# Two-layer attention kernel: nine of 64 copies of transposed shares moved from VectorE to ScalarE

## The chip, the cores and the metric

One core of one Trainium2 chip. The metric is the time of one execution on the device in microseconds, median of several runs. The profile is one further execution of the same program.

## The reference

Two transformer decoder layers over `x` of 2 batches x 512 tokens x 128 features, 16 heads of 8 features. Each layer has self attention, cross attention with a context of 77 tokens, and a feed-forward part. The change touches the self attention of the first layer, which is quantised:

```python
def _fq(x, delta, zp, n_bits):
    xi = _round_ste(x / delta) + zp
    xq = jnp.clip(xi, 0.0, 2.0 ** n_bits - 1.0)
    return (xq - zp) * delta
...
sim = jnp.einsum('bhid,bhjd->bhij', _fq(q, dq, 128.0, 8), _fq(k, dk, 128.0, 8)) * SCALE
attn = jax.nn.softmax(sim, axis=-1)
out = jnp.einsum('bhij,bhjd->bhid', _fq(attn, dw, 0.0, 8), _fq(v, dv, 128.0, 8))
out = out.transpose(0, 2, 1, 3).reshape(b, n, D)
return out @ wo + bo
```

So each of 2 x 16 heads has a 512x512 matrix of shares, rounded to integers and held at 255 from above, times the integer values.

## The kernel before

Everything lies in SBUF and the order of work is written out by hand, one queue for each engine, with semaphores between them. The first layer's self attention goes over 32 heads i (batch 0, then 1), each in two halves j of 256 queries; u = 2i + j counts the 64 units. For a unit:

- TensorE makes two 128x512 score matmuls into PSUM banks 2j and 2j+1 (`scores`, L957), which must be free of the head before (`a_exp`).
- VectorE takes the row maximum of both (`row_max`, L1497).
- ScalarE makes two exponentials with their row sums (`exps`, L607).
- VectorE takes the reciprocals of the sums (`row_rec`, L1504), ScalarE scales them (`scaled`, L599).
- GpSimd multiplies by them and adds 1024 into fp16, so that the integer share stands in the low bits (`quantise`, L437, two instructions).
- TensorE transposes the eight 128x128 blocks into bank 4+j as fp16 (`transposes`, L970).
- VectorE copies the bank to SBUF as bf16, less 1024 and at most 255 (`evacuate`, L1510, 128x1024). The copied tile is `pT[:, j]`.
- TensorE multiplies by the values: 2 x 4 matmuls with 8 columns each (`pv`, L982).

The units are staggered. TensorE's queue, in iteration u, has `scores(u)`, `transposes(u-4)`, `pv(u-5)`, and then what `prepare(u)` and a few `if u ==` lines place there: batch 1's projections (L868 is that of its values, at u = 14), the context, and the glue to the next stage. VectorE's queue, for head i (`step`, L1512):

```python
def step(i, full=True):
    row_max(i, 0)
    row_rec(i - 1, 1)
    if full:
        evacuate(i - 2, 0)
    row_max(i, 1)
    row_rec(i, 0)
    if full:
        evacuate(i - 2, 1)
```

Heads 1 to 15 are written out with other work between the steps (quantisation of batch 1, the context's integers with L1427 and L1431 after head 12, biases); heads 16 to 31 run in loops of the engine (`steps`, L1548). ScalarE's queue, for head i (`exp_head`, L610), is `exps(i, 0)`, `scaled(i-1, 1)`, `exps(i, 1)`, `scaled(i, 0)`, with conversions between heads (`integers`, L558), in loops from head 16 on (`exp_scores`, L617). GpSimd's queue is `quantise` for all units in loops, with two block masks of the context's keys in between (`block_diagonal`, L457: after head 15 and after head 17).

The cross attention of this layer already copies some of its transposed shares on ScalarE as 255 less the share (L670), with `above` = 1024 + 255, negated values `v2n` and one product with a tile `top` of 255 added.

Of the kernel before, what the change touches and what calls it, by code (L numbers as in the profile page):

```python
# [24 lines left out]
BF16 = mybir.dt.bfloat16  # L25
FP16 = mybir.dt.float16
ALU = mybir.AluOpType
# [3 lines left out]
P = 128  # L31
# [29 lines left out]
FILL = 3  # L61
FILL_WAIT = 10
FILL_UNIT = 0
GH = 4

LN_NAMES = ["L0_xattn_ln1_g", "L0_xattn_ln1_b", "L0_xattn_ln2_g", "L0_xattn_ln2_b", "L0_xattn_ln3_g", "L0_xattn_ln3_b",
# [13 lines left out]
def build(nc, ins, out):  # L80
    ctx = ExitStack()
    with ctx:
        def sb(name, shape, dt=F32):
            return ctx.enter_context(nc.sbuf_tensor(name, shape, dt))

        def sem(name):
            return ctx.enter_context(nc.semaphore(name))
# [63 lines left out]
        k2bd = sb("k2bd", [P, B, G4, M], BF16)  # L151
        v2i = sb("v2i", [M, B, P], BF16)
        v2n = sb("v2n", [M, B, P], BF16)
        top = sb("top", [M, P], BF16)
        kT1 = sb("kT1", [P, B * M])
        k1bd = sb("k1bd", [P, B, G4, M])
        v1x = sb("v1x", [M, B * H * VE + 32])
# [67 lines left out]
        x_scores, x_max, x_sub, x_exp, x_chain, x_norm, x_16, x_T0, x_T1, x_pv = (sem("x_" + n) for n in  # L225
            ["scores", "max", "sub", "exp", "chain", "norm", "16", "T0", "T1", "pv"])
        x_evac0, x_evac1, c_top, c_neg = (sem(n) for n in ["x_evac0", "x_evac1", "c_top", "c_neg"])
        y_scores, y_max, y_sub, y_exp, y_T, y_evac, y_pv, y_ox, y_oT, y_rec, y_norm = (sem("y_" + n) for n in
            ["scores", "max", "sub", "exp", "T", "evac", "pv", "ox", "oT", "rec", "norm"])

# [21 lines left out]
        def feat(b):  # L252
            return slice(N * b, N * b + N)
# [138 lines left out]
        def _(pool):  # L392
# [62 lines left out]
            def block_diagonal(src, dst):  # L455
                for b in range(B):
                    pool.tensor_tensor(dst[:, b], src[:, b * M:(b + 1) * M].unsqueeze(1).to_broadcast([P, G4, M]),  # L457
                                       headmask4[:].unsqueeze(2).to_broadcast([P, G4, M]), ALU.mult).then_inc(c_bd, 1)
# [5 lines left out]
            def quantise_heads(first, last):  # L464
                with pool.Fori(first, last) as k:
                    for r in range(2):
                        for j in range(2):
                            quantise(2 * k + r, r, j)

            quantise_heads(1, 8)  # L470
            pool.wait_ge(k_head4, 1)
            pool.wait_ge(q_int, 7)
            block_diagonal(k2T, k2bd)
            quantise_heads(8, 9)
            pool.wait_ge(c_kv1, 3)
            block_diagonal(kT1, k1bd)
# [60 lines left out]
        def _(act):  # L537
# [72 lines left out]
            def exp_head(i, r):  # L610
                exps(i, r, 0)
                if not (isinstance(i, int) and i == 0):
                    scaled(i - 1, 1)
                exps(i, r, 1)
                scaled(i, 0)

            def exp_scores(first, last):  # L617
                with act.Fori(first, last) as k:
                    for r in range(2):
                        exp_head(2 * k + r, r)  # L620

            for i in range(H):
                exp_head(i, i % 2)
                if i == 1:
                    norm_out(1)
                if i == 4:
                    key_part(0, 1)
                if i == 6:
                    key_part(1, 1)
                if i == 7:  # L630
                    integers(5, qi[:, feat(1)])
                if i == 9:
                    integers(6, vi[:, feat(1)])
                if i == 10:
                    context_copy()
                if i == 12:
                    integers(7, k2T[:], width=B * M)
                    act.wait_ge(qclip, 8)
                    nc.scalar.activation(v2n[:].rearrange("m b n -> m (b n)"), qt2[0:M, 0:B * P], ACT.Copy,
                                         bias=RND, scale=-1.0).then_inc(c_neg, 1)  # L640
                    integers(8, v2i[:].rearrange("m b n -> m (b n)"), rows=M, width=B * P)
                if i == 15:
                    kv1_copies()
# [208 lines left out]
        def _(pe):  # L852
# [90 lines left out]
            def scores(u):  # L943
# [9 lines left out]
                for q in range(2):  # L953
                    if u >= 2:
# [2 lines left out]
                    mm(ps[:, 2 * j + q, :], q4[:, b, t, at:at + P], k_z[:, b, t, g, :],  # L957
                       start=True, stop=True).then_inc(a_scores, 1)

            def transposes(u):  # L960
                i, j = u // 2, u % 2
                if u >= 2:
                    pe.wait_ge(a_evac, u - 1)
                for _ in range(FILL_UNIT):
                    mm(ps[:, 4 + j, :], vi[:, 0:P], vi[:, feat(0)], start=True, stop=True)
                pe.wait_ge(a_quant, u + 1)
                for q in range(2):
                    for k in range(NB):
                        at = (q * NB + k) * P
                        t = pe.transpose(bank16(4 + j)[:, at:at + P], p16[:, i % 2, j, q, k * P:(k + 1) * P],  # L970
                                         ident16[:])
                t.then_inc(a_T, 1)

            def pv(u):
                i, j = u // 2, u % 2
                b, h = i // H, i % H
                pe.wait_ge(a_evac, u + 1)
                for q in range(2):
                    for k in range(NB):
                        at = (2 * j + q) * P + h * DH  # L980
                        w = (NB * b + k) * P + h * DH
                        t = mm(ps[:, 6 + b, at:at + DH], pT[:, j, q, k, :], vi[:, w:w + DH],  # L982
                               start=(k == 0), stop=(k == NB - 1))
                t.then_inc(a_pv, 1)

            pe.wait_ge(i_place, 6)
# [35 lines left out]
            def cross_pv(v):  # L1022
                b = v // NB
                row = (v % NB) * P
                if v == 0:
                    pe.wait_ge(c_top, 2)
                    pe.wait_ge(c_neg, 1)
                for half, made in enumerate((x_evac0, x_evac1)):
                    if half == HV // 8:
                        mm(ps[:, 6 + b, row + HV * DH:row + P], top[:], v2i[:, b, HV * DH:P], start=True, stop=False)  # L1030
                    pe.wait_ge(made, v + 1)
                    for h in range(8 * half, 8 * half + 8):
                        at = row + h * DH
                        vals = v2n if h >= HV else v2i
                        t = mm(ps[:, 6 + b, at:at + DH], xpT[:, h * P:(h + 1) * P],
                               vals[:, b, h * DH:(h + 1) * DH], start=(h < HV), stop=(h < HV or h == H - 1))
                t.then_inc(x_pv, 1)
# [32 lines left out]
                    pe.wait_ge(q_int, 9)  # L1070
                    cross_scores(0)
            out_T(1)
            pe.wait_ge(a_evac, UNITS)
            for v in range(1, B * NB + 1):
                if v == NB:
                    pe.wait_ge(q_int, 10)
# [306 lines left out]
        def _(dve):  # L1383
# [128 lines left out]
# [4 lines that stand above are left out]
                    evacuate(i - 2, 0)  # L1516
                row_max(i, 1)
                row_rec(i, 0)
                if full:
                    evacuate(i - 2, 1)  # L1520

            row_max(0, 0)
# [23 lines left out]
                    add_bias(1, BIASES[0], 2, 2)  # L1546

            def steps(first, last):  # L1548
                with dve.Fori(first, last) as i:
                    step(i)  # L1550

            def output0(b, stage):
# [274 lines left out]
```

## Time and profile before

| | us |
|---|---|
| median of 3 runs | 444.74 (444.54 to 445.65) |
| the profiled execution | 443.75 |
| its span, first to last instruction | 442.0 |
| first layer's self attention, about | 20 to 165 of the span |

Mean granted TensorE clock 0.90 of full speed. In the rows below a timeline row gives the start, the duration, the engine, the line of the kernel and the tiles; instructions of one line that follow each other are one row with their count; in brackets stands the engine's idle time ahead of it and who ended it. A row of a group gives busy time, mean ns of one, and the idle time ahead. PE is TensorE, DVE VectorE, ACT ScalarE, POOL GpSimd, PEld TensorE's weight loads, which overlap PE.

### The profile page before, as it was taken

What the parts mean: (1) busy time and instruction counts of PE and PEld (TensorE: products, weight loads), DVE (VectorE), ACT (ScalarE), POOL (GpSimd) and SP (SyncE); (2) the same over time, 40 slices, a digit from 0 to 9 for tenths busy, and PEclk for the clock granted to TensorE, in tenths of its full rate; (3) what the DMA queues carried; (4) which work ended last, traced back from release to release, by engine and by line L of the source; (5) the groups of instructions that cost most, each with busy time, mean ns of one, the idle gap of its engine ahead of it and who ended that gap; (6) DMA issues with size and microseconds to landing.
All of it is one profiled execution on the core that took longest, in us unless ns stands there. A gap on an engine that the chain in (4) does not pass through costs nothing.

```text
span 442.0 us, 8955 instructions
## 1 busy us (share of the span) xinstructions
PE 331.0 (75%) x3104; PEld 207.5 (47%) x3138; DVE 319.2 (72%) x599; ACT 256.3 (58%) x571; POOL 160.8 (36%) x249
## 2 busy tenths in 40 slices
PE   2677767677756762535798988789989997898796
PEld 2244545544534451324665643344434434566564
DVE  4798999899999968989737569887730309465440
ACT  2486788698967832546651530035678864777332
POOL 4056567578766661334501332003234430000000
PEclk9898899889989865755589999999999999999799
DMA  6418532000000009970000167600000000000001
GB/s 199 134 48 244 189 94 30 0 2 1 1 2 0 2 15 274 280 197 6 1 2 1 45 168 217 190 10 0 2 11 1 0 2 1 0 1 3 0 1 47
DMA packets 24730, 26.79 MB, mean 61 GB/s; under 512 B 1436, under 2 KB 24142, under 8 KB 24398
## 3 DMA queue, kind: packets, MB, share of 16 engines
q1 hardware_dynamic: 24676, 26.28, 21.1%
q8 instruction: 25, 0.41, 0.4%
q14 instruction: 13, 0.11, 0.1%
q10 hardware_dynamic: 16, 0.00, 0.0%
HBM read 9.43 MB, written 3.77 MB: 30 GB/s over the span
## 4 chain that ended last, share of the span: by engine, by line
PE 38%; DVE 31%; issue 12%; ACT 11%; POOL 4%; DVEq 1%; DMA 1%; POOLq 0%; ACTq 0%
DVE nmax L1497 8%; PE ps L1116 3%; DVE share L1510 3%; PE ps L1227 3%; DVE nm L1668 3%; DVE xmax L1588 3%; PE ps L864 3%; PE ps L1213 3%; ACT arena L607 3%; PE ps L1192 2%; PE ps L1019 2%; PE ps L1364 2%; PE ps L890 2%; PE ps L1306 2%; POOL arena L487 2%
## 5 line engine op out<-in xcount | busy, mean ns | idle before, releaser
L437 POOL TENSOR_SCALAR share<-arena,prec 128x512 f16<-128x512 f32 x128 | 89.7, 701 | 57.6 <-ACT prec L599 51.5
L607 ACT ACTIVATE arena<-ps,nmax 128x512 f32<-128x512 f32 x128 | 86.8, 684 | 31.2 <-DVE nmax L1497 31.0
L1497 DVE TENSOR_REDUCE nmax<-ps 128x2 f32<-128x1024 f32 x64 | 77.7, 1215 | 5.1 <-PE ps L957 4.8
L957 PE MATMUL ps<-k_st,q_st 128*128 128x512 bf16 x108 | 42.6, 418 | 15.2 <-ACT arena L607 13.0
L524 POOL TENSOR_SCALAR_AFFINE_SELECT arena<-arena 128x256 f32<-128x256 f32 x64 | 24.5, 407 | 67.7 <-ACT arena L753 67.7
L424 POOL TENSOR_TENSOR rstd<-vareps,neghalf 128x4 f32<-128x4 f32 x12 | 12.1, 1011 | 98.0 <-DVE vareps L1413 97.9
L970 PE MATMUL ps<-ident,share 128*128 128x128 f16 x512 | 42.5, 230 | 5.6 <-POOL share L437 5.3
L1510 DVE TENSOR_SCALAR share<-ps 128x1024 bf16<-128x1024 f16 x64 | 43.4, 679 | 2.5 <-PE ps L970 2.4
L970 PEld LDWEIGHTS ps<-ident,share 128*128 128x128 f16 x512 | 35.8, 104 | 15.8 <-issue 6.6
L982 PE MATMUL ps<-vi,share 128*128 128x8 bf16 x512 | 22.9, 168 | 19.1 <-DVE share L1510 17.8
L1710 DVE TENSOR_REDUCE nm<-ps 128x128 f32 (+1 forms) x64 | 28.3, 487 | 8.5 <-PE ps L1194 7.5
L751 ACT ACTIVATE arena<-ps 128x512 f32<-128x512 f32 x32 | 19.4, 607 | 22.4 <-PE ps L1213 19.2
L1588 DVE TENSOR_REDUCE xmax<-ps 128x16 f32<-128x1232 f32 x16 | 22.9, 1433 | 12.6 <-PE ps L1296 10.8
L1436 DVE TENSOR_TENSOR x<-ps,x 128x512 f32<-128x512 f32 x12 | 8.3, 690 | 32.8 <-PE ps L890 19.2
L982 PEld LDWEIGHTS ps<-vi,share 128*128 128x128 bf16 x512 | 18.5, 98 | 26.4 <-DVE share L1510 26.0
L487 POOL TENSOR_TENSOR arena<-arena,xrec 128x1232 f32<-128x1232 f32 x8 | 17.9, 2247 | 27.9 <-DVE xrec L1602 27.9
L957 PEld LDWEIGHTS ps<-k_st,q_st 128*128 128x128 bf16 x128 | 12.6, 101 | 30.1 <-ACT arena L607 24.8
L1019 PE MATMUL ps<-ident,x 128*77 128x128 f16 x128 | 14.7, 303 | 15.4 <-ACT x L663 15.4
L607 ACT ACTIVATION_READ_ACCUMULATOR arena<-ps,nmax 128x1 f32 x128 | 25.4, 199 | 0.0
L1213 PE MATMUL ps<-q_st,k_st 128*128 128x128 bf16 (+3 forms) x121 | 24.0, 296 | 1.7 <-DMA q_st<-scr_m 0.7
L1668 DVE TENSOR_REDUCE nm<-ps 128x4 f32<-128x512 f32 (+3 forms) x16 | 23.2, 1487 | 1.3 <-PE ps L1170 1.1
L1227 PE MATMUL ps<-arena,v 128*32 128x128 f32 (+3 forms) x256 | 23.7, 441 | 0.2 <-POOL arena L524 0.2
(200 smaller groups left out, 687.7 us busy)
## 6 DMA issues: line engine op xcount, KB each, us to landing
q_st<-zeros SPq DMA_DIRECT2D x1, 4096.0 KB, 17.1
k_st<-zeros SPq DMA_DIRECT2D x1, 4096.0 KB, 31.6
q_st<-scr_q SPq DMA_DIRECT2D x6, 384.0 KB
k_st<-scr_k SPq DMA_DIRECT2D x6, 384.0 KB
k_st<-zeros SPq DMA_DIRECT2D x1, 2048.0 KB, 10.8
k_st<-zeros SPq DMA_DIRECT2D x1, 1536.0 KB, 8.1
scr_i<-q_st SPq DMA_DIRECT2D x2, 384.0 KB, 2.6
scr_k<-share SPq DMA_DIRECT2D x5, 128.0 KB, 2.4
```

The costliest lines, as they stand in the source:

```text
L437: w = pool.tensor_scalar(p16[:, r, j, q, :], pexp[:, r, j, q, :], prec[:, j, q:q + 1], H16, ALU.mult, ALU.add)
L607: nc.scalar.activation(pexp[:, r, j, q, :], ps[:, 2 * j + q, :], ACT.Exp, bias=nmax[:, j, q:q + 1], accum_out=psums[:, j, q:q + 1]).then_i ...
L957: mm(ps[:, 2 * j + q, :], q4[:, b, t, at:at + P], k_z[:, b, t, g, :], start=True, stop=True).then_inc(a_scores, 1)
L970: t = pe.transpose(bank16(4 + j)[:, at:at + P], p16[:, i % 2, j, q, k * P:(k + 1) * P], ident16[:])
L982: t = mm(ps[:, 6 + b, at:at + DH], pT[:, j, q, k, :], vi[:, w:w + DH], start=(k == 0), stop=(k == NB - 1))
L1213: t = mm(ps[:, bank, at:at + n], k_st[:, i * N + k * P:i * N + (k + 1) * P], q_st[:, i * N + k * P:(i + 1) * N], start=True, stop=True)
L1227: t = mm(ps[32 * g:32 * g + 32, 5 + r, k * P:N], v1[:, w:w + 32], pt1[:, r, g, KOFF[k]:KOFF[k] + N - k * P], start=(k == 0), stop=(k == NB ...
L1497: nc.vector.tensor_reduce(nmax[:, j, :], ps[:, 2 * j:2 * j + 2, :], AX.X, ALU.max, negate=True)\
L1510: ts(pT[:, j], bank16(4 + j), H16, 255.0, ALU.subtract, ALU.min).then_inc(a_evac, 1)
L1588: nc.vector.tensor_reduce(xmax[:].rearrange("p (k h) -> p k h", k=4), s_view, AX.X, ALU.max)\
L1668: nc.vector.tensor_reduce(nm0[:, q, g, :], ps[:, bank:bank + 4, at:at + (q + 1) * P], AX.X, ALU.max, negate=True).then_inc(m_max, 1)
L1710: nc.vector.tensor_reduce(nmflat[:, bass.ds(i + (NB - 1) * H * b + H * q, 1)], ps[:, q % banks, 0:(q + 1) * P], AX.X, ALU.max, negate=True)\
```

## The change

For the nine heads i = 4, 7, ..., 28 the copy of the second half leaves VectorE's queue. ScalarE makes it instead, after all of head i + 2, as relu(1279 - x), which is 255 less the share and not below zero. The values for these units are negated (`vn`, made once for each batch by GpSimd), and for each of the two query blocks four matmuls with a tile of 255 and the plain values are added to the same PSUM region, since (255)v + (255 - s)(-v) = s v. Those of the first block stand ahead of the wait for ScalarE's copy, those of the second behind it. Because the heads now differ, VectorE's and ScalarE's loops over heads 16 to 31 are written out.

```diff
+TOP_HEADS = tuple(range(4, 2 * H - 2, 3))
...
-        top = sb("top", [M, P], BF16)
+        top = sb("top", [P, P], BF16)
+        vn = sb("vn", [P, B * NB * P], BF16)
...
+            def negate_values(b):
+                pool.wait_ge(q_int, 3 * (b + 1))
+                pool.tensor_scalar(vn[:, feat(b)], vi[:, feat(b)], -1.0, None, ALU.mult).then_inc(v_neg, 1)
+
+            negate_values(0)
             quantise_heads(1, 8)
             pool.wait_ge(k_head4, 1)
             pool.wait_ge(q_int, 7)
             block_diagonal(k2T, k2bd)
+            negate_values(1)
             quantise_heads(8, 9)
...
+            def copy_top(i):
+                if i == TOP_HEADS[0]:
+                    act.wait_ge(c_top, 2)
+                act.wait_ge(a_T, 2 * i + 2)
+                act.wait_ge(a_pv, 2 * i)
+                nc.scalar.activation(pT[:, 1], bank16(5), ACT.Relu, bias=above[:], scale=-1.0).then_inc(a_top, 1)
+
             def exp_scores(first, last):
-                with act.Fori(first, last) as k:
-                    for r in range(2):
-                        exp_head(2 * k + r, r)
+                for i in range(2 * first, 2 * last):
+                    exp_head(i, i % 2)
+                    if i - 2 in TOP_HEADS:
+                        copy_top(i - 2)
 
             for i in range(H):
                 exp_head(i, i % 2)
+                if i - 2 in TOP_HEADS:
+                    copy_top(i - 2)
...
+            def by_top(u):
+                return u % 2 == 1 and u // 2 in TOP_HEADS
+
+            def wait_copied(u):
+                tops = sum(by_top(w) for w in range(u + 1))
+                if by_top(u):
+                    pe.wait_ge(a_top, tops)
+                else:
+                    pe.wait_ge(a_evac, u + 1 - tops)
+
             def transposes(u):
                 i, j = u // 2, u % 2
                 if u >= 2:
-                    pe.wait_ge(a_evac, u - 1)
+                    wait_copied(u - 2)
...
-                pe.wait_ge(a_evac, u + 1)
+                vals = vn if by_top(u) else vi
+                if by_top(u):
+                    pe.wait_ge(c_top, 1)
+                    pe.wait_ge(v_neg, b + 1)
+                else:
+                    wait_copied(u)
                 for q in range(2):
+                    at = (2 * j + q) * P + h * DH
+                    if by_top(u):
+                        for k in range(NB):
+                            w = (NB * b + k) * P + h * DH
+                            mm(ps[:, 6 + b, at:at + DH], top[:], vi[:, w:w + DH], start=(k == 0), stop=False)
+                        wait_copied(u)
                     for k in range(NB):
-                        at = (2 * j + q) * P + h * DH
                         w = (NB * b + k) * P + h * DH
-                        t = mm(ps[:, 6 + b, at:at + DH], pT[:, j, q, k, :], vi[:, w:w + DH],
-                               start=(k == 0), stop=(k == NB - 1))
+                        t = mm(ps[:, 6 + b, at:at + DH], pT[:, j, q, k, :], vals[:, w:w + DH],
+                               start=(k == 0 and not by_top(u)), stop=(k == NB - 1))
                 t.then_inc(a_pv, 1)
...
-                if full:
+                if full and i - 2 not in TOP_HEADS:
                     evacuate(i - 2, 1)
...
             def steps(first, last):
-                with dve.Fori(first, last) as i:
+                for i in range(first, last):
                     step(i)
```

## Rows read from the trace of the kernel before

**Rows 1.** Busy time by stretches, 20 to 165 us; first the columns.
```profile
core 0: us, PE busy (x) PEld busy (x) DVE busy (x) ACT busy (x) POOL busy (x), PEclk, DMA share, GB/s
...
20.00:165.00 145.00, 103.88 (x1195) 70.03 (x1213) 135.06 (x229) 109.65 (x335) 95.16 (x137) 0.90 0.17 48
```
**Rows 2.** Groups of instructions from 60 to 140 us: busy us, mean ns.
```profile
L437 POOL TENSOR_SCALAR share<-arena,prec 128x512 f16<-128x512 f32 x75 | 52.7, 703 | 24.3 <-ACT prec L599 20.6
...
L1497 DVE TENSOR_REDUCE nmax<-ps 128x2 f32<-128x1024 f32 x38 | 46.1, 1214 | 1.7 <-PE ps L957 1.6
```
**Rows 3.** Timeline of one plain head (26 to 27): start us, us, engine, line.
```profile
136.94 0.69 DVE L1510 TENSOR_SCALAR share<-ps 128x1024 bf16<-128x1024 f16 x1
136.97 0.69 ACT L607 ACTIVATE arena<-ps,nmax 128x512 f32<-128x512 f32 x1 [0.16 <-DVE nmax L1497]
...
137.54 1.22 DVE L1497 TENSOR_REDUCE nmax<-ps 128x2 f32<-128x1024 f32 x1
...
137.68 0.35 PE L982 MATMUL ps<-vi,share 128*128 128x8 bf16 x8 [0.17 <-DVE share L1510]
...
137.90 0.38 PE L957 MATMUL ps<-k_st,q_st 128*128 128x512 bf16 x1
...
138.31 0.29 ACT L599 ACTIVATE prec<-rsum,rscal 128x2 f32<-128x2 f32 x1
...
138.47 0.39 PE L957 MATMUL ps<-k_st,q_st 128*128 128x512 bf16 x1 [0.20 <-ACT arena L607]
...
138.87 0.69 ACT L607 ACTIVATE arena<-ps,nmax 128x512 f32<-128x512 f32 x1 [0.27 <-DVE nmax L1497]
...
139.37 1.21 DVE L1497 TENSOR_REDUCE nmax<-ps 128x2 f32<-128x1024 f32 x1
```
**Rows 4.** VectorE's timeline: first maxima of heads 11, 12 and 21, 22.
```profile
68.42 1.22 DVE L1497 TENSOR_REDUCE nmax<-ps 128x2 f32<-128x1024 f32 x1
...
72.01 1.21 DVE L1497 TENSOR_REDUCE nmax<-ps 128x2 f32<-128x1024 f32 x1
...
109.84 1.22 DVE L1497 TENSOR_REDUCE nmax<-ps 128x2 f32<-128x1024 f32 x1
...
113.53 1.22 DVE L1497 TENSOR_REDUCE nmax<-ps 128x2 f32<-128x1024 f32 x1
```
**Rows 5.** ScalarE: the cross attention's copies, and a scaling with its follower.
```profile
L670 ACT ACTIVATE xpT<-ps,above x8: 1092/1103/1111, 182.3 to 224.2; 77x1024 bf16<-77x1024 f16 x8
...
40.72 0.29 ACT L599 ACTIVATE prec<-rsum,rscal 128x2 f32<-128x2 f32 x1
40.91 0.62 ACT L568 ACTIVATE q_st<-arena 128x512 bf16<-128x512 f32 x1
```
**Rows 6.** TensorE's timeline: two score matmuls back to back.
```profile
147.63 0.76 PE L957 MATMUL ps<-k_st,q_st 128*128 128x512 bf16 x2
```
**Rows 7.** Timeline at head 6: ScalarE's scaling, TensorE's projection of batch 1's values.
```profile
50.02 0.29 ACT L599 ACTIVATE prec<-rsum,rscal 128x2 f32<-128x2 f32 x1
...
50.02 2.07 PE L868 MATMUL ps<-w_L_xattn_a_wv,nT 128*128 128x128 f32 x8 [0.30 <-DVE qt L1427]
```
**Rows 8.** Timeline at head 12: the context's integers.
```profile
76.71 0.33 ACT L558 ACTIVATE k2T<-qt 128x154 bf16<-128x154 f32 x1
...
77.23 0.52 DVE L1431 TENSOR_SCALAR qt<-qt 77x256 f32<-77x256 f32 x1
```
**Rows 9.** GpSimd's masks and shares, and who waits behind them.
```profile
95.46 1.35 POOL L457 TENSOR_TENSOR k2bd<-k2T,headmask 128x308 bf16<-128x308 bf16 x2
96.91 6.10 POOL L437 TENSOR_SCALAR share<-arena,prec 128x512 f16<-128x512 f32 x8
...
98.52 0.61 PE L970 MATMUL ps<-ident,share 128*128 128x128 f16 x8 [0.88 <-POOL share L437]
...
99.33 0.69 DVE L1510 TENSOR_SCALAR share<-ps 128x1024 bf16<-128x1024 f16 x1
```
**Rows 10.** TensorE's timeline near 152 us.
```profile
152.03 0.36 PE L982 MATMUL ps<-vi,share 128*128 128x8 bf16 x8 [1.26 <-DVE share L1510]
...
152.85 0.61 PE L957 MATMUL ps<-k_st,q_st 128*128 128x512 bf16 x1 [0.46 <-ACT arena L607]
```

More of the change, by code:

```diff
@@ L227, in build @@
         x_evac0, x_evac1, c_top, c_neg = (sem(n) for n in ["x_evac0", "x_evac1", "c_top", "c_neg"])
+        a_top, v_neg = (sem(n) for n in ["a_top", "v_neg"])
         y_scores, y_max, y_sub, y_exp, y_T, y_evac, y_pv, y_ox, y_oT, y_rec, y_norm = (sem("y_" + n) for n in
@@ L1029, in cross_pv @@
                     if half == HV // 8:
-                        mm(ps[:, 6 + b, row + HV * DH:row + P], top[:], v2i[:, b, HV * DH:P], start=True, stop=False)
+                        mm(ps[:, 6 + b, row + HV * DH:row + P], top[0:M, :], v2i[:, b, HV * DH:P], start=True, stop=False)
                     pe.wait_ge(made, v + 1)
@@ L1072, in _ @@
             out_T(1)
-            pe.wait_ge(a_evac, UNITS)
+            pe.wait_ge(a_evac, UNITS - len(TOP_HEADS))
+            pe.wait_ge(a_top, len(TOP_HEADS))
             for v in range(1, B * NB + 1):
```

## The prediction, made blind

> **What bounds the kernel now.** First the busy time by stretches [rows 1]: from 20 to 165 us, the first layer's self attention, VectorE is busy 135.06 of 145 us, TensorE 103.88, ScalarE 109.65, GpSimd 95.16. VectorE is the one with almost no idle time. Then the groups of instructions in the middle of it [rows 2]: per half head VectorE does one maximum (1214 ns). Then the order of time in one plain head [rows 3]. In each half VectorE also does one reciprocal and one copy of transposed shares (0.69 us), ScalarE two exponentials (0.69 us each) and a small scaling. Call the heads k and k+1. The second maximum of k is followed by the exponentials at 136.97 (two) and the scaling at 138.31; ScalarE then has nothing until 138.87. On TensorE the products with the values (L982, 137.68) begin right after VectorE's copy of 136.94 ends at 137.63, and the second scores of head k+1 (137.90, 138.47) stand behind them in the same queue. They end at 138.86, and the maximum that reads them starts at 139.37. So TensorE has 0.5 us in hand, and VectorE sets the pace, one half head in 1.83 to 1.90 us.
>
> **What the change takes away.** VectorE loses nine of 64 copies. A maximum starts 0.60 us after the start of the copy ahead of it (136.94 to 137.54) [rows 3], as the ends overlap, so 9 x 0.60 = 5.4 us of VectorE's queue. The loops on VectorE and ScalarE are also written out. A written-out head takes 3.59 us (68.42 to 72.01) [rows 4], one in the loop 3.69 (109.84 to 113.53) [rows 4]: 0.10 us per head for 16 heads, where VectorE bounds.
>
> **What ScalarE gets.** Nine copies of 128x1024 from PSUM. The same operation on 77 partitions takes 1103 ns [rows 5]; the duration goes by the elements of a partition, so I take 1.10. It cannot fit into ScalarE's pause: the scaling at 138.31 lets the next instruction start 0.19 us later (40.72 to 40.91) [rows 5], at 138.50, and the next exponential starts at 138.87. Of 1.10 us, 0.37 lies in the pause. By ScalarE alone the exponentials of the next half would start about 0.7 us late, and VectorE, which needs their sums for its reciprocal, about 0.55 us late (it has some 0.2 us of slack there).
>
> **What stands behind the wait.** This is the term that decides. The products of the copied half now wait for ScalarE. VectorE's copy came early in the half head (ended 137.63); ScalarE's comes after its second pair of exponentials, as the code puts it behind the whole of head k. In the time of rows 3 it would run from 138.50 to 139.60. In TensorE's queue the products stand ahead of the second scores of head k+1; so these wait too, although their own operands are long ready. From the copy's end: 0.05 us to the products (137.63 to 137.68) [rows 3]; 8 products take 0.22 us until the next score matmul (137.68 to 137.90) [rows 3], and 12 now follow the wait (of the eight added ones with the constant 255, four run ahead of it and four behind), 0.33 us; two score matmuls back to back 0.76 us [rows 6]; some 0.06 us to the maximum. That gives 139.60 + 0.05 + 0.33 + 0.76 + 0.06 = 140.80, where the maximum started at 139.37: **1.43 us late**. After it VectorE has its full row of work, so nothing is made up before the next head. The 0.60 us that it saves lies ahead of this maximum, in time that it now waits; the late exponentials (0.55 us) are covered by the larger delay. A lower bound is 0.55 (if TensorE's queue were not held up), an upper one 1.43 + 0.44 + 0.1 = 2.0, at TensorE's slower clock.
>
> Seven of nine copies follow this pattern (heads 7, 13, 16, 19, 22, 25, 28): 10.0 us. Head 4's copy falls where the fp32 projection of batch 1's values stands behind the same products. In before it starts at 50.02, when the scaling does too [rows 7]; now the copy ends at 50.02 + 0.19 + 1.10 = 51.31 and the projection starts at 51.69: 1.67 us. Head 10's copy stands ahead of the context's integers on ScalarE [rows 8]: the conversion of 76.71 would start at 77.58 and end at 77.91, and VectorE's step of 77.23, which needs its buffer, would start at 77.96: 0.75 us, and the projections' maxima behind it shift alike. Sum 12.4 us.
>
> **GpSimd.** It gets two negations of 128x512 bf16, about 0.70 us each by the mean of its 128x512 and 128x308 instructions [rows 2, 9]. The first falls at the start, where GpSimd waits for ScalarE anyway: nothing. The second stands in a row without a gap: block masks of 1.35 us at 95.46, then 6.10 us of shares; TensorE waits for them (0.88 us until 98.52) and VectorE's copy at 99.33 comes 0.2 us after those transposes end [rows 9]. So 0.7 us late costs 0.5; bounds nothing (a late head ahead gives GpSimd time) and 0.7.
>
> **The loops.** In three heads some four half heads of six still go at VectorE's pace; 5.3 such groups in the 16 looped heads, 4 x 0.05 x 5.3 = 1.1 us back; bounds 0 and 1.6.
>
> **TensorE's clock.** After an idle stretch of 1.26 us the score matmul at 152.85 takes 0.61 us, against 0.39 before [rows 10, 3]: the granted clock is at the lower of its two levels there, 1.2 GHz. Each head with a ScalarE copy now adds an idle stretch of nearly 2 us on TensorE. The rows show both outcomes after such a pause, so I add it for two of the nine: 2 x 0.4 = 0.8 us; bounds 0 and all nine, 3.6 us. The Trainium skill (TensorE: Matmul & The Clock Gate, "HAM oscillation — how this bites in real kernels") warns that a matmul engine which keeps pausing between bursts swings between the two clocks; by it the sum would take this for all nine, about 3.6 us.
>
> **Sum.** 12.4 + 0.5 - 1.1 + 0.8 = 12.6 us on the profiled execution's 443.75: 456.4. The work behind the attention follows it unchanged. The median of the runs, 444.74, is 1.0 us above the profiled execution, so I forecast 457.0 for the median. This kernel's measurement can tell 0.3%, about 1.3 us, from no change.
>
> **Rivals.**
> 1. Only ScalarE's lateness counts: TensorE's queue is not held, or the wait is short because the copy starts earlier than I place it. For it: ScalarE is idle 35 of 145 us [rows 1]. Against: code order and the place of L982 in rows 3. Then 8 x 0.55 + 0.75 + 0.5 - 1.1 = 4.6, so 449. Chance 0.12.
> 2. Faster: VectorE is the bound and its relief arrives whole. Its place is the maximum behind each copy, its price -0.60 x 9 - 0.10 x 16 = -7.0 us, so 438. It decides if ScalarE's copy ends no more than 0.5 us (TensorE's slack in rows 3) after VectorE's did, at 138.1 instead of 139.6; ScalarE's exponentials of that half would have to run after it. For it: VectorE's 93% busy share [rows 1]. Chance 0.08.
> 3. The clock stays low after every held-up head. The price is two score matmuls of 0.61 instead of 0.39 us, a little for the products, 0.4 us in all nine [rows 10], and up to 2 us more where other stretches lose their 0.5 us of slack: 456.5 (the forecast without its clock term) + 3.6 + about 1, 461. This is the rule of the skill's page just named, carried through. For it: slow rows exist after pauses of this length. Against: the mean granted clock of the stretch is 0.90 although TensorE already pauses in each half head [rows 1]. Chance 0.18.
> 4. No change: the copy overlaps partly and loops, relief and delay cancel, or the copy costs less on ScalarE than the row says. It needs the delay per copy to fall below 0.2 us. Chance 0.05.
>
> **How the numbers follow.** My forecast has 0.57, rivals 1 and 3 together 0.30, all slower: 0.87. Faster is rival 2, 0.08, and same rival 4, 0.05. The forecast's own bounds: per copy 1.2 to 1.6 us, GpSimd 0 to 0.7, loops 0 to 1.6, clock 0 to 3.6, which is 453 to 461. The range reaches down to rival 1 and up past rival 3, 448 to 463, and leaves out rivals 2 and 4.
>
> **What would show it.** L1510 on VectorE 55 times, nine new ScalarE rows of about 1.10 us. Right: L982 and L957 of TensorE idle behind those rows nine times for almost 2 us, and a gap on VectorE ahead of the maximum that follows, whose releaser is the scores; two maxima there 3.2 us apart instead of 1.8. VectorE's idle time between 20 and 175 us rises by about 18 us (12.6 late and 5.4 saved). Rival 1 would show VectorE idle ahead of the reciprocal instead, released by ScalarE; rival 2 a head of about 3.4 us with no such gaps; rival 3 score matmuls of 0.61 us in most heads. I am wrong if the maximum behind a ScalarE copy is not late, if the products wait for something else, or if the stage behind the attention changes its length by more than 1 us.

## The result, and the profile after

| | before | changed |
|---|---|---|
| median of 5 runs, us | 444.74 (442.52 to 447.04) | 459.21 (455.06 to 462.13) |
| ratio | | 1.0299 (95%: 1.0252 to 1.0345) |
| the profiled execution, us | 443.75 | 459.50 |
| its span, us | 442.0 | 457.7 |
| mean granted TensorE clock | 0.900 | 0.866 |
| first to last maximum of the self attention, us | 136.21 | 149.56 |

One of the changed kernel's five executions (462.13 us, granted clock 0.841) ran in a slower state; the median includes it, and the ratios here and below are taken without such executions. The ratios of the experiments are to executions of the kernel before made beside them, with medians of 444.62 to 444.93 us.

The last line is from the first and the last of the 64 starts of the row maximum. It is worth reading beside the median: it leaves out the start and the 285 to 290 us behind the attention, which differ by up to 5 us between profiled executions of kernels that are the same there. But it comes from a single execution, and some waits differ between executions of the same code: up to head 15 the kernel before and unrolled (below) have the same code, and the first takes 0.6 us more, 0.78 of it at one maximum of head 7. So a difference of some tenths in this figure shows little by itself. All later comparisons give both. Before and after:

```profile
19.33 1.23 DVE L1497 TENSOR_REDUCE nmax<-ps 128x2 f32<-128x1024 f32 x1
...
155.54 1.22 DVE L1497 TENSOR_REDUCE nmax<-ps 128x2 f32<-128x1024 f32 x1
```

```profile
19.82 1.22 DVE L1537 TENSOR_REDUCE nmax<-ps 128x2 f32<-128x1024 f32 x1 [0.53 <-PE ps L976]
...
169.38 1.23 DVE L1537 TENSOR_REDUCE nmax<-ps 128x2 f32<-128x1024 f32 x1 [1.83 <-PE ps L976]
```

Of the 15.7 us that the span grew by, 13.4 lie between these two rows, 0.5 ahead and 1.9 behind.

The same stretch by busy time, changed kernel, and its groups on VectorE and TensorE from 20 to 180 us (columns as in [rows 1, 2]):

```profile
20.00:179.00 159.00, 114.67 (x1289) 77.46 (x1288) 130.15 (x220) 118.50 (x344) 98.52 (x139) 0.83 0.15 44
```

```profile
L1537 DVE TENSOR_REDUCE nmax<-ps 128x2 f32<-128x1024 f32 x64 | 77.9, 1217 | 21.4 <-PE ps L976 20.6
L1550 DVE TENSOR_SCALAR share<-ps 128x1024 bf16<-128x1024 f16 x55 | 36.9, 673 | 3.6 <-PE ps L999 3.3 <-issue 0.3
L1544 DVE RECIPROCAL rsum<-psums 128x2 f32<-128x2 f32 x64 | 9.9, 155 | 2.0 <-ACT arena L616 1.4
...
L1021 PE MATMUL ps<-vi,share 128*128 128x8 bf16 x440 | 20.1, 169 | 13.0 <-DVE share L1550 11.7
...
L1021 PE MATMUL ps<-vn,share 128*128 128x8 bf16 x72 | 4.2, 169 | 17.3 <-ACT share L631 17.3
```

VectorE has 55 copies left and does less work, but sits idle 159.00 - 130.15 = 28.9 us, against 9.9 in [rows 1]. Most of it stands ahead of the maximum and ends with the scores. TensorE in turn idles 17.3 us ahead of nine groups of products, and what ends that is ScalarE's copy. One of the nine, head 25's copy behind head 27's exponentials, in order of time:

```profile
151.07 0.69 ACT L616 ACTIVATE arena<-ps,nmax 128x512 f32<-128x512 f32 x1 [0.16 <-DVE nmax L1537]
151.22 1.23 DVE L1537 TENSOR_REDUCE nmax<-ps 128x2 f32<-128x1024 f32 x1
151.46 0.24 PE L1017 MATMUL ps<-vi,top 128*128 128x8 bf16 x4
...
151.75 0.68 ACT L616 ACTIVATE arena<-ps,nmax 128x512 f32<-128x512 f32 x1
152.32 0.20 ACT L616 ACTIVATION_READ_ACCUMULATOR arena<-ps,nmax 128x1 f32 x1
152.41 0.29 ACT L608 ACTIVATE prec<-rsum,rscal 128x2 f32<-128x2 f32 x1
...
152.60 1.11 ACT L631 ACTIVATE share<-ps,above 128x1024 bf16<-128x1024 f16 x1
...
153.76 0.26 PE L1021 MATMUL ps<-vn,share 128*128 128x8 bf16 x4 [2.06 <-ACT share L631]
...
154.08 0.59 PE L976 MATMUL ps<-k_st,q_st 128*128 128x512 bf16 x2
...
154.71 1.23 DVE L1537 TENSOR_REDUCE nmax<-ps 128x2 f32<-128x1024 f32 x1 [1.38 <-PE ps L976]
```

Read it down: the scores of 154.08 need the banks that the two exponentials of 151.07 and 151.75 read. These end, with their row sums, at 152.52, so the scores could start at about 152.6; but in TensorE's queue they stand behind the products of 153.76, and these behind the copy that ends at 153.71. The two maxima are 3.49 us apart, where 1.79 is VectorE's pace. At seven of the nine copies (heads 7, 13, 16, 19, 22, 25, 28) the maximum starts 1.00 to 1.45 us after the copy's end.

### The profile page after: what moved, and what is told of

Read it like the earlier page. It is cut to its first block, busy times and chain, and to the rows that moved or that the text cites. A ratio compares the mean times of both kernels' runs of the same rounds, so it can differ in the third digit from the quotient of the medians.

```text
span 457.7 us, 8978 instructions
## 1 busy us (share of the span) xinstructions
PE 349.2 (76%) x3210; PEld 217.6 (48%) x3210; DVE 313.6 (69%) x590; ACT 265.3 (58%) x580; POOL 164.4 (36%) x251
## 4 chain that ended last, share of the span: by engine, by line
PE 43%; DVE 27%; ACT 13%; issue 11%; POOL 4%; DMA 1%; DVEq 0%; POOLq 0%; ACTq 0%
DVE nmax L1537 6%; ACT arena L616 4%; PE ps L1267 4%; PE ps L1156 3%; PE ps L976 3%; DVE share L1550 3%; PE ps L1253 3%; PE ps L883 3%; PE ps L1232 3%; DVE nm L1708 3%; DVE xmax L1628 3%; PE ps L909 2%; PE ps L1404 2%; PE ps L1058 2%; PE ps L999 2%
## 5 line engine op out<-in xcount | busy, mean ns | idle before, releaser
L976 PE MATMUL ps<-k_st,q_st 128*128 128x512 bf16 x128 | 51.7, 453 | 8.2 <-ACT arena L616 7.0
L999 PE MATMUL ps<-ident,share 128*128 128x128 f16 x512 | 47.4, 247 | 5.9 <-POOL share L440 5.9
L999 PEld LDWEIGHTS ps<-ident,share 128*128 128x128 f16 x512 | 40.5, 113 | 21.7 <-issue 13.3
L1550 DVE TENSOR_SCALAR share<-ps 128x1024 bf16<-128x1024 f16 x55 | 36.9, 673 | 3.6 <-PE ps L999 3.3
L1628 DVE TENSOR_REDUCE xmax<-ps 128x16 f32<-128x1232 f32 x16 | 22.9, 1433 | 12.4 <-PE ps L1336 10.8
L1021 PE MATMUL ps<-vi,share 128*128 128x8 bf16 x440 | 20.1, 169 | 13.0 <-DVE share L1550 11.7
L1253 PE MATMUL ps<-q_st,k_st 128*128 128x512 bf16 (+3 forms) x128 | 25.3, 301 | 0.8 <-DMA q_st<-scr_m 0.6
L1021 PEld LDWEIGHTS ps<-vi,share 128*128 128x128 bf16 x440 | 17.3, 102 | 18.1 <-DVE share L1550 17.8
L1633 DVE TENSOR_TENSOR arena<-ps,xmax 128x1232 f32<-128x1232 f32 x16 | 23.1, 1441 | 0.8 <-ACT arena L818 0.3
```

The source lines that it names most:

```text
L1021: t = mm(ps[:, 6 + b, at:at + DH], pT[:, j, q, k, :], vals[:, w:w + DH], start=(k == 0 and not by_top(u)), stop=(k == NB - 1))
L1253: t = mm(ps[:, bank, at:at + n], k_st[:, i * N + k * P:i * N + (k + 1) * P], q_st[:, i * N + k * P:(i + 1) * N], start=True, stop=True)
L1550: ts(pT[:, j], bank16(4 + j), H16, 255.0, ALU.subtract, ALU.min).then_inc(a_evac, 1)
L1628: nc.vector.tensor_reduce(xmax[:].rearrange("p (k h) -> p k h", k=4), s_view, AX.X, ALU.max)\
```

## The experiments

The second column is the median in us, the last one the time from first to last maximum in the profiled execution.

| kernel | median, range | ratio to before (95%) | attention, us |
|---|---|---|---|
| before | 444.74 | | 136.21 |
| the change | 459.21, 455.06 to 462.13 | 1.0299 (1.0252 to 1.0345) | 149.56 |
| unrolled | 441.63, 439.85 to 445.54 | 0.9940 (0.9904 to 0.9976) | 133.77 |
| form_on_dve | 442.53, 438.64 to 445.90 | 0.9923 (0.9886 to 0.9960) | 134.24 |
| negations_only | 444.58, 442.50 to 448.92 | 1.0015 (0.9981 to 1.0049) | 135.75 |
| late_products | 452.17, 451.57 to 455.50 | 1.0168 (1.0113 to 1.0222) | 142.57 |
| early_copy | 451.43, 450.01 to 455.71 | 1.0139 (1.0097 to 1.0181) | 143.76 |
| filled_pause | 460.35, 458.07 to 462.05 | 1.0339 (1.0294 to 1.0383) | 150.27 |
| no_copy | 444.17, 440.57 to 447.99 | 0.9967 (0.9933 to 1.0000) | 135.90 |
| relief_alone | 441.98, 438.30 to 444.45 | 0.9939 (0.9913 to 0.9965) | 133.96 |
| relief_late_rec | 439.30, 438.17 to 440.64 | 0.9879 (0.9857 to 0.9900) | 131.97 |
| unrolled_late_rec | 441.71, 439.30 to 441.98 | 0.9926 (0.9901 to 0.9950) | 133.98 |
| chosen_heads | 441.54, 437.41 to 444.98 | 0.9916 (0.9884 to 0.9949) | 132.44 |
| chosen_late_rec | 442.69, 440.47 to 446.20 | 0.9958 (0.9928 to 0.9987) | 133.09 |

Each is an edit of the changed kernel.

**Loops alone: unrolled.**

```diff
-TOP_HEADS = tuple(range(4, 2 * H - 2, 3))
+TOP_HEADS = ()
...
-            negate_values(0)
...
-            negate_values(1)
```

> Only VectorE's and ScalarE's loops over heads 16 to 31 written out; no head is copied by ScalarE, no negation. Queue theory (the loss is TensorE's queue behind ScalarE's late copy): 1.6 us faster than before (0.10 us for each of 16 heads), about 443. Rival, that the written-out loops cost (fetching of instructions): slower than before by 1 us or more.

It is faster than before, by 0.6% (0.24 to 0.96%). In the attention it is 2.4 us. Of these 1.8 lie from head 16 on, where the code differs and the looped heads now go at 1.79 us a half as the others do; 1.6 was expected. The other 0.6 lie in heads 0 to 15, whose code is the same: VectorE's wait of 0.70 us for TensorE, ahead of head 7's second maximum, is absent in this execution. So the baseline of everything that the copies do is 133.8 us, or 134.4 with heads 0 to 15 as in the kernel before, and not 136.2.

**The form without ScalarE: form_on_dve.** VectorE copies the nine halves in its old place; the rest of the form stays.

```diff
+            def top_on_vector(i):
+                dve.wait_ge(a_T, 2 * i + 2)
+                dve.wait_ge(a_pv, 2 * i)
+                ts(pT[:, 1], bank16(5), H16 + TOP, 0.0, ALU.subtract, ALU.min).then_inc(a_top, 1)
...
-                vals = vn if by_top(u) else vi
+                vals = vi
```

> The nine halves keep the form with 255 and eight more matmuls, but VectorE copies them in its old place, as min(x - 1279, 0), with plain values. Queue theory: the added matmuls lie in TensorE's slack of 0.5 us, so as without them, 442.5 to 444.5. Rival, that the added matmuls (72, 0.1 to 0.2 us a head) are on the path: 445 to 446.

The attention takes 0.5 us more with the 72 added matmuls (134.24 against 133.77), 0.42 of it at head 26's first maximum alone. That is no more than single executions differ by, and the medians can't tell the two kernels apart.

**The negations alone: negations_only.** The empty tuple as above, but `negate_values` kept twice.

> Loops written out and both negations on GpSimd, but no head copied by ScalarE and no added matmuls. The change's trace shows 1.50 us for each negation, not 0.70. Theory, that GpSimd has no slack where they stand: 0.7 us lost ahead of head 4 (some of it found again at TensorE's pause in head 5) and 1.5 to 2 us around heads 18 and 19, so about 2 us above the kernel with only the loops written out: 443 to 445. Rival, that a late head hides them as predicted: within 0.7 us of it.

Nearly 2.0 us over unrolled in the attention (135.75 against 133.77) and 2.95 us in the median: this takes away all that the loops gave. The first negation makes head 4's first maximum 0.70 us late (4.14 us after the one ahead of it instead of 3.44), of which 0.38 is left by head 6; the second costs 2.04 at heads 18 and 19. The reason stands in GpSimd's timeline, here of the changed kernel:

```profile
95.92 1.47 POOL L440 TENSOR_SCALAR share<-arena,prec 128x512 f16<-128x512 f32 x2 [0.32 <-ACT prec L608]
98.96 1.47 POOL L440 TENSOR_SCALAR share<-arena,prec 128x512 f16<-128x512 f32 x2 [1.57 <-PE ps L999]
100.50 1.36 POOL L460 TENSOR_TENSOR k2bd<-k2T,headmask 128x308 bf16<-128x308 bf16 x2
101.83 1.49 POOL L475 TENSOR_SCALAR vn<-vi 128x512 bf16<-128x512 bf16 x1
103.41 6.13 POOL L440 TENSOR_SCALAR share<-arena,prec 128x512 f16<-128x512 f32 x8
```

One negation takes 1.49 us, twice one of the share instructions beside it with the same number of elements (1.47 for two). It stands in the row that had no gap already in [rows 9], and TensorE's transposes behind it now wait:

```profile
105.02 0.61 PE L999 MATMUL ps<-ident,share 128*128 128x128 f16 x8 [1.83 <-POOL share L440]
```

In negations_only this wait is 2.61 us. So in the changed kernel the second negation costs less: from head 18's first to head 19's first maximum pass 4.21 us, where unrolled takes 3.80 and negations_only 5.84. But filled_pause (below), which holds up the same heads, takes 5.64 there, so the 0.4 us of the changed kernel's one trace is not a firm figure.

**The products behind the next scores: late_products.**

```diff
                 if u < UNITS:
                     scores(u)
+                if u >= 6 and by_top(u - 6):
+                    pv(u - 6)
...
-                if u >= 5:
+                if u >= 5 and not by_top(u - 5):
                     pv(u - 5)
```

> ScalarE copies as in the change, but TensorE's products of the copied half stand behind the scores of the next half instead of ahead of them. Queue theory: the 1.4 us or more for each copy falls to what ScalarE's own lateness costs, 0.55 us, so 448 to 451, and the VectorE gap ahead of the maximum (released by the scores) gives way to one ahead of the reciprocal (released by ScalarE). Rival, that ScalarE's added 1.1 us is what costs, wherever the products stand: 457 or more, as the change.

Same work, another order in TensorE's queue: 7.0 us of the attention come back (149.56 to 142.57) and as much of the median. VectorE's gaps change as expected, from the scores to ScalarE's sums (from 20 to 180 us):

```profile
L1539 DVE TENSOR_REDUCE nmax<-ps 128x2 f32<-128x1024 f32 x64 | 77.8, 1215 | 8.4 <-PE ps L976 7.9
L1552 DVE TENSOR_SCALAR share<-ps 128x1024 bf16<-128x1024 f16 x55 | 37.1, 675 | 4.2 <-PE ps L999 4.0 <-issue 0.3
L1546 DVE RECIPROCAL rsum<-psums 128x2 f32<-128x2 f32 x64 | 9.9, 155 | 7.5 <-ACT arena L616 7.2
```

The median of 452.17 lies above the expected 448 to 451, because ScalarE's own lateness costs more than 0.55 us a copy and the negations more than 0.5: 142.57 less 133.77 (loops), 0.5 (form) and 2.0 (negations) leaves 6.3 us, 0.70 for each copy. In this trace the negations do cost their 2.0 (5.83 us at heads 18 and 19). 1.12 us of the 6.3 is a wait of VectorE for TensorE ahead of head 23's first maximum; without it 0.58 is left for each copy, close to the 0.55.

**ScalarE's copy earlier: early_copy.**

```diff
             def exp_head(i, r):
                 exps(i, r, 0)
                 if not (isinstance(i, int) and i == 0):
                     scaled(i - 1, 1)
+                if i - 2 in TOP_HEADS:
+                    copy_top(i - 2)
                 exps(i, r, 1)
                 scaled(i, 0)
```

> ScalarE copies ahead of the second exponentials of head i + 2 instead of behind them; products stay where the change has them. Queue theory: the copy now ends 0.2 us after VectorE's did in the kernel before, so TensorE's queue is not held, and what is left is the lateness of ScalarE's exponentials, 0.5 to 0.75 us for each of nine, plus the negations' 2 us: 448 to 452. Rival, that ScalarE's work costs the same wherever it stands: 457 or more.

As expected: 451.43, 7.8 us less than the change, and 5.8 us of the attention come back in the profiled execution, which at 455.71 us took longer than the median. Both edits end TensorE's long wait in different ways and give nearly the same, so the wait is one cause and ScalarE's added time another that neither removes. Here TensorE waits 0.27 us for the copy, and the reciprocal becomes the late one:

```profile
146.19 1.11 ACT L624 ACTIVATE share<-ps,above 128x1024 bf16<-128x1024 f16 x1
...
147.19 0.69 ACT L616 ACTIVATE arena<-ps,nmax 128x512 f32<-128x512 f32 x1
147.35 0.26 PE L1019 MATMUL ps<-vn,share 128*128 128x8 bf16 x4 [0.27 <-ACT share L624]
...
148.67 0.17 DVE L1542 RECIPROCAL rsum<-psums 128x2 f32<-128x2 f32 x1 [0.85 <-ACT arena L616]
```

**The clock: filled_pause.** 24 matmuls more in each pause, overwritten by the products that follow.

```diff
                     if by_top(u):
+                        for k in range(24 if q == 0 else 0):
+                            mm(ps[:, 6 + b, at:at + DH], top[:], vi[:, feat(b)][:, 0:DH], start=True, stop=True)
```

> The change, with 24 further matmuls of 8 columns in TensorE's pause ahead of each wait for ScalarE's copy (their results are overwritten). Queue theory with a small part of the clock: the granted clock rises a little, the time falls by 0 to 2 us from the change's 459. Rival, that the pauses' clock makes most of the loss: mean clock back to 0.89 or more and 4 us or more faster. If the fillers themselves hold the queue, the gap ahead of the maximum grows by what they last beyond the pause.

A miss: 0 to 2 us faster was expected, and it is 460.35, 1.1 above the change, with a granted clock of 0.848 against 0.866 in the profiled executions. The rival's 4 us did not come either. But the fillers cover only 0.60 us of a pause (152.42 to 153.02) and leave 1.46:

```profile
152.42 0.74 PE L1016 MATMUL ps<-vi,top 128*128 128x8 bf16 x24
153.02 0.24 PE L1019 MATMUL ps<-vi,top 128*128 128x8 bf16 x4
154.72 0.26 PE L1023 MATMUL ps<-vn,share 128*128 128x8 bf16 x4 [1.46 <-ACT share L631]
```

So the run shows that this much filling does not help; whether a filled pause would hold the clock stays open.

**No copy at all: no_copy, then relief_alone.** What is VectorE's relief worth? In both, the nine copies are left out and nobody waits for them, so the products of these halves use old data. The second also leaves out the negations and uses plain values.

```diff
-                if by_top(u):
-                    pe.wait_ge(a_top, tops)
-                else:
+                if not by_top(u):
                     pe.wait_ge(a_evac, u + 1 - tops)
```

> The copy of the nine halves is left out altogether (the products read what the tile held before), and nobody waits for it; the added matmuls and negations stay. Queue theory: VectorE's relief of up to 0.6 us for each of nine, 5.4 at most, but the scores are ready only 0.4 to 0.5 us sooner than the maximum, so 0.4 to 0.6 each, with the loops 438 to 440. Rival, that VectorE's relief was worth little to begin with: 442 or more.

This missed: 444.17 and 135.90, no better than negations_only with all its copies (135.75). Hence:

> The nine copies are left out (the products read what the tile held before), without negations and with plain values; loops written out, added matmuls kept. Ring theory: from one second maximum over exponentials, sums, reciprocal and the copy of the first half to the next second maximum is 1.25 + 1.48 + 0.69 = 3.42 us, against 3.58 of VectorE's own work, so the relief is at most 0.16 us for each copy and less after it: first to last maximum 132.5 to 134.2 us, against 133.8 with only the loops written out; time 440 to 442.5. Rival, that VectorE sets the pace alone: 9 x 0.6 less, first to last maximum 128.8 to 129.5.

133.96 us, against 133.77 with all copies and 134.24 with copies and added matmuls. Nine copies of 0.67 us taken off the busiest engine, with no one else doing them, are worth between nothing and 0.3 us in all, in this order of VectorE's queue. Around head 16, relief_alone:

```profile
88.64 1.21 DVE L1527 TENSOR_REDUCE nmax<-ps 128x2 f32<-128x1024 f32 x1
...
89.89 0.69 ACT L614 ACTIVATE arena<-ps,nmax 128x512 f32<-128x512 f32 x1 [0.16 <-DVE nmax L1527]
90.03 1.22 DVE L1527 TENSOR_REDUCE nmax<-ps 128x2 f32<-128x1024 f32 x1
...
91.36 0.17 DVE L1534 RECIPROCAL rsum<-psums 128x2 f32<-128x2 f32 x1
...
91.45 0.69 DVE L1540 TENSOR_SCALAR share<-ps 128x1024 bf16<-128x1024 f16 x1
...
92.06 1.22 DVE L1527 TENSOR_REDUCE nmax<-ps 128x2 f32<-128x1024 f32 x1
```

The maximum of 90.03 comes 0.40 us sooner, after 1.39 instead of 1.79. But the next thing in VectorE's queue is the reciprocal of sums that ScalarE makes only after the maximum of 88.64: 1.25 us to its start, 1.47 to both sums, and then reciprocal and copy, 0.70. That is 3.42 us for two halves whatever VectorE is spared, against 3.58 in unrolled, and head 17's first maximum gives the 0.16 back (2.03 us after the one ahead, 1.88 in unrolled). Where VectorE has other work in its queue, the relief does arrive at first: head 7's first maximum comes 0.69 us sooner (2.31 instead of 3.00).

**The reciprocals behind the copies: relief_late_rec.** To test that ring, the reciprocals move.

```diff
-                row_rec(i - 1, 1)
                 if full:
                     evacuate(i - 2, 0)
+                row_rec(i - 1, 1)
                 row_max(i, 1)
-                row_rec(i, 0)
                 if full and i - 2 not in TOP_HEADS:
                     evacuate(i - 2, 1)
+                row_rec(i, 0)
```

> As relief_alone, and VectorE's reciprocals stand behind the copies instead of ahead of them. Ring theory: the sum of the second exponentials is then needed 0.6 us later, so the relief of a copy goes up to what the scores allow, 0.4 us: first to last maximum 129.5 to 132.5 us. Rival, that something else closes the ring (GpSimd, TensorE): as relief_alone within 0.5 us.

131.97 us, 2.0 less than relief_alone, and 2.7 less in the median. At the same place:

```profile
86.93 1.21 DVE L1527 TENSOR_REDUCE nmax<-ps 128x2 f32<-128x1024 f32 x1
...
88.31 1.23 DVE L1527 TENSOR_REDUCE nmax<-ps 128x2 f32<-128x1024 f32 x1
...
89.45 0.68 DVE L1540 TENSOR_SCALAR share<-ps 128x1024 bf16<-128x1024 f16 x1
...
90.05 0.15 DVE L1534 RECIPROCAL rsum<-psums 128x2 f32<-128x2 f32 x1
90.12 1.21 DVE L1527 TENSOR_REDUCE nmax<-ps 128x2 f32<-128x1024 f32 x1
```

3.19 us for the two halves, 0.23 less, and 0.22 less at head 22 in the same way. So in these places the ring through the reciprocal was what held the relief back. It is not shown for the whole 2.0 us: 0.46, 0.41 and 0.47 of them lie at maxima of heads 5, 14 and 26, whose waits also differ between the other kernels. And still only 1.8 us of the nine copies' 5.4 arrive against unrolled.

**The reciprocals alone: unrolled_late_rec.** All 64 copies on VectorE.

> Only the loops written out and the reciprocals behind the copies; all 64 copies on VectorE. Ring theory: VectorE's own work of 3.58 us a head bounds here, so no change from the kernel with only the loops written out, 133.3 to 134.3 us from first to last maximum, 440.5 to 442.5. Rival, that the later reciprocal makes GpSimd late where it has no slack (heads 16 to 20): 0.5 to 2 us more.

133.98, and a median of 441.71 where unrolled has 441.63: with all copies in place the new order is worth nothing that the medians can tell. (This trace has 0.67 us more than unrolled at head 7's second maximum, as the kernel before has, so a few tenths in its favour can't be excluded.)

**Better heads: chosen_heads, chosen_late_rec.** The copies where ScalarE waits for other work of VectorE.

```diff
+TOP_HEADS = (4, 6, 8, 12, 17, 21, 23, 27)
...
-            negate_values(0)
-            quantise_heads(1, 8)
+            quantise_heads(1, 3)
+            negate_values(0)
+            quantise_heads(3, 7)
+            negate_values(1)
+            quantise_heads(7, 8)
```

> Eight other heads (4, 6, 8, 12, 17, 21, 23, 27), those behind which VectorE has other work and ScalarE a pause of 0.7 us or more; products behind the next scores; the negations placed where GpSimd waits, after heads 5 and 13. Queue theory: ScalarE's copy fits the pause and VectorE's relief of 0.6 us arrives, 8 x 0.6 = 4.8 us below the kernel with only the loops written out (441.6): 436 to 439. Rival, that VectorE's relief is worth about 0.16 us a head as in the maxima of the kernel without copies (3.42 us for two against 3.58): 440 to 442. Rival, that the added work of ScalarE and GpSimd costs here too: above 442.

132.44, 1.3 us less than unrolled, where 4.8 were expected: a miss, and the time of the first rival, 0.16 us for each of eight copies. The 0.6 to 0.7 us does arrive behind a copy (head 7's first maximum comes 2.31 us after the one ahead of it, 3.00 in unrolled), but the next head takes it back (head 8's after 3.24 instead of 2.48). The median, 441.54, cannot be told from unrolled's. The second version had six heads, ScalarE's copies behind its conversions and the reciprocals behind the copies:

> Six heads (4, 8, 17, 21, 23, 27) on ScalarE behind its other conversions, products late, negations where GpSimd waits, reciprocals behind the copies. Ring theory: the 0.6 us that chosen_heads won behind each copy and lost again a head later is kept in half of the cases: first to last maximum 130.5 to 132.5 us against 132.4 of chosen_heads, time 438 to 441. Rival, that the loss a head later comes from ScalarE's lateness alone: 132.4 or more.

133.09, and a median of 442.69: another miss. Head 8's first maximum still comes after 3.21 us instead of unrolled's 2.48. The rows between it and the maximum of 51.34 show where:

```profile
52.95 0.69 DVE L1554 TENSOR_SCALAR share<-ps 128x1024 bf16<-128x1024 f16 x1 [0.41 <-PE ps L1001]
...
53.63 1.00 DVE L1517 TENSOR_TENSOR q_st<-arena,q_st 128x512 bf16<-128x512 f32 x1
54.55 1.21 DVE L1541 TENSOR_REDUCE nmax<-ps 128x2 f32<-128x1024 f32 x1
```

The step of 53.63 starts 2.29 us after the maximum instead of 1.79, as the copy ahead of it waits for its transposes; these stand behind head 4's products, for which TensorE sat idle 1.11 us until the first negation, now at 50.26, was done. And the step takes 1.00 us where unrolled has 0.77 (54.55 comes 0.92 behind its start, not 0.69). The two make up the 0.73. In chosen_heads TensorE has the same wait of 1.11 us and the step takes 0.95. How much a better place for that negation would give was not tried. By the medians neither version beats the kernel that only has its loops written out.

## Why the prediction was right, and which of its steps missed

The forecast was 457.0 in 448 to 463, slower at 0.87; the measured 459.21 lies 2.2 above. The mechanism was the one forecast. That the sum came so close is in part luck: two waits that had no step and loops that gave back more than I took work against each other. (The bounds of 453 to 461 were added to the profiled execution's 443.75; from the median of 444.74 they are 454 to about 463. The stated range holds either way.) By its own steps:

- **TensorE's queue behind ScalarE's copy** was the deciding term, and it is there nine times as described: idle 17.3 us ahead of the products, ended by the copy, and late_products takes it away by the order of the queue alone. In size, I compare the changed trace with unrolled place by place: the maximum ahead of the held one, the held one and the one behind. The nine copies add 1.71, 1.78, 0.77, 1.78, 1.75, 1.34, 1.09, 1.07 and 1.75 us (heads 4 to 28; head 23's wait, below, is not in it), 13.0 in all. The forecast had 12.4, and 0.8 for the clock.
- **Rival 1**, ScalarE's lateness alone, is not an alternative but the part beneath. Taken alone by late_products it costs 0.70 us a copy, or 0.58 without one wait for TensorE, where I had 0.55. The queue adds 7.0 us in the attention, 0.78 a copy, on top.
- **Head 10** was 0.77 us late, as forecast (0.75). **Head 4** was 1.71 us late at the maximum, having come 0.69 us early to the one ahead, so 1.0 net, not 1.67: the relief was real in that place, since VectorE had other work there. (Against unrolled, which has no wait at this maximum, it is 1.8 net.)
- **Two costs had no step.** Head 23's first maximum waits 1.70 us for TensorE and comes 1.61 later than in unrolled: the output projection in fp32 starts behind the late products of head 19, at 125.25, and the scores only at 127.09. early_copy has the same copies, but its queue is hardly held; its maximum comes after 2.00 us, as in unrolled (1.97), which supports that the late queue is the reason. Head 29's second maximum waits 0.96 us for TensorE and comes 0.90 later; the reason was not tried.

```profile
127.95 1.23 DVE L1537 TENSOR_REDUCE nmax<-ps 128x2 f32<-128x1024 f32 x1 [1.70 <-PE ps L976]
```

- **GpSimd.** I took 0.70 us for a negation from instructions of the same size but other types, and one from bf16 to bf16 took 1.50. I put the first at nothing, and it made head 4's first maximum 0.70 us late. For both I had 0.5 us; alone they cost 2.0. In the changed kernel's trace the second cost 0.4, within the bounds of 0 to 0.7 that I gave because a late head ahead gives GpSimd time; filled_pause, with the same late heads, has 1.8.
- **The loops** give more than the 1.1 us that I took: 1.8 us alone from head 16 on, beyond my bound of 1.6, 0.7 of it at head 26's first maximum.
- **The clock** fell from 0.900 to 0.866 over the execution and to 0.83 in the stretch, where [rows 1] have 0.90. I added it for two of nine copies. The trace has the lower level, 1.2 GHz, behind seven: their two score matmuls take 1.01 to 1.06 us together, as at 97.07, where the granted clock is 0.50. Behind the copies of heads 19 and 25 they take 0.63 and 0.59. In the seven plain places the maximum comes 1.42 to 1.45 us after the copy's end at the lower level (five) and 1.00 to 1.03 at the higher (two), 9.2 us in all. I had 7 x (0.05 + 0.33 + 0.76 + 0.06) + 0.8 = 9.2. So the size is right by luck: my path was 0.2 us too long for the higher level and my count of the lower one too small. What the lower clock costs in the other heads, the runs do not size.

```profile
97.07 1.01 PE L976 MATMUL ps<-k_st,q_st 128*128 128x512 bf16 x2
...
98.12 1.23 DVE L1537 TENSOR_REDUCE nmax<-ps 128x2 f32<-128x1024 f32 x1 [1.82 <-PE ps L976]
```

- The Trainium skill (TensorE: Matmul & The Clock Gate, "HAM oscillation — how this bites in real kernels") warns of a swing between the two levels when matmuls pause between bursts. This trace agrees with it behind seven of nine copies. **Rival 3** was thus closer in its mechanism than its chance of 0.18 says.
- **Rival 2** was priced wrong, though it did not happen. It counted 0.60 us for each copy that VectorE loses. The runs without any copy show at most 0.3 us for all nine in this order of VectorE's queue, and 1.8 with the reciprocals behind the copies. In the order that the change keeps, even a free engine for the copies would not have made it pay more than the written-out loops do.
- **VectorE's idle time** was to rise by about 18 us and rose by 18.9. The stage behind the attention changed by 1.9 us, more than the 1 us that I allowed; the other kernels, unchanged there, scatter from 284.8 to 289.8 us in that stage, so it says nothing of the change.

## What to carry to other kernels

Before moving work off the busiest engine, follow one turn of the loop through all engines: in a plain head here it took 3.42 us where the busy engine took 3.58, so 0.67 us less work was worth 0.16 at best in that order of its queue. Then ask at which moment the new engine will finish, and what stands behind the consumer in its queue; the same copy, 1.8 us later in its head than in early_copy, held up scores that did not need it. And compare with a version that has only the side effects of the edit: written-out loops gained 0.6% and would have hidden part of the loss.

## What the hardware showed that I had not expected

- GpSimd: `tensor_scalar` of 128x512 took 1.49 to 1.51 us from bf16 to bf16, and 0.70 us from fp32 to fp16.
- ScalarE: the copy of 128x1024 fp16 from PSUM took 1.11 us in all nine, and 77x1024 1.10; between 77 and 128 partitions it made no difference.
- With VectorE's and ScalarE's queues in loops a head took 3.69 us, and 3.58 with both written out, although the trace shows no gap as wide: it is spread over maxima that come 0.05 to 0.1 us later. Which of the two loops costs it, no run shows.
